# Four slots of half-experts moved from the last group of expert slots to the last but one

### Which function is being tuned?

```python
# x: (16, 256, 256); E = 8 experts, F = 1024, TOPK = 2
gate_probs = softmax(x @ w_gate)
topk_vals, topk_idx = top_k(gate_probs, 2)
...
gu = einsum('bsd,edh->ebsh', x, w_gate_up)      # D -> 2F
g, u = split(gu, 2, axis=-1)
act = silu(g) * u
expert_out = einsum('ebsf,efd->ebsd', act, w_down)   # F -> D
out = x + einsum('bse,ebsd->bsd', gate_probs, expert_out)
```

### Which lines change?

The mixed slots become slots 60 to 63 (MIX = 60), and slots 64 to 67 are plain ones, the last slot of each stream. The tables of slots give the twelfth slot of every stream the numbers 64 to 67. All counts that the scatters signal are shifted, since a mixed slot signals twice. The second half of the fourth mixed slot is loaded after slot 60, where it was loaded after slot 64. The loops of the engines end one group of four slots earlier, and that group is written out. One more table step compares the experts of slots 64 to 67 with the first halves of 60 to 63. The diff, without the constants of some waits:

```diff
@@ -58,6 +58,16 @@
...
 LATE = NSLOT - EARLY
+MIX = NSLOT - 2 * STREAMS
+
+
+def mixed_slot(s):
+    return isinstance(s, int) and MIX <= s < MIX + MIXED
+
+
+def scattered_by(s):
+    return 16 * (s + 1) + (16 * min(max(s - MIX + 1, 0), MIXED) if isinstance(s, int) else 0)
+
 assert MIXED == STREAMS and NSLOT == GROUPS * STREAMS
@@ -584,33 +594,33 @@
...
-                    row = sp.value_load(half_tab[0:1, 0, s - FULL, h:h + 1], min_val=0, max_val=DUMMY)
+                    row = sp.value_load(half_tab[0:1, 0, s - MIX, h:h + 1], min_val=0, max_val=DUMMY)
...
-                sp.dma_start(entry_b[:, s - FULL:s - FULL + 1],
+                sp.dma_start(entry_b[:, s - MIX:s - MIX + 1],
...
-                if isinstance(s, int) and s >= FULL:
-                    return sp.value_load(half_tab[0:1, 1, s - FULL, 0:1], min_val=0, max_val=E - 1)
+                if mixed_slot(s):
+                    return sp.value_load(half_tab[0:1, 1, s - MIX, 0:1], min_val=0, max_val=E - 1)
...
-                if isinstance(s, int) and s >= FULL:
-                    return sp.value_load(half_tab[0:1, 2, s - FULL, 0:1], min_val=0, max_val=1)
+                if mixed_slot(s):
+                    return sp.value_load(half_tab[0:1, 2, s - MIX, 0:1], min_val=0, max_val=1)
...
-                    sp.wait_ge(gu_ps, FP * (FULL + m - 3) + FP)
+                    sp.wait_ge(gu_ps, FP * (MIX + m - 3) + FP)
...
-                    sp.wait_ge(down_ps, FULL + m - 3 + 1)
+                    sp.wait_ge(down_ps, MIX + m - 3 + 1)
@@ -770,10 +780,11 @@
...
             load_second(2)
-            slots(11, GROUPS - 3)
-            for s in range(FULL - 2 * STREAMS, FULL):
+            slots(11, GROUPS - 4)
+            for s in range(MIX - 2 * STREAMS, FULL):
                 slot(s, s % STREAMS, s // STREAMS, True, s + STREAMS < FULL)
-            load_second(3)
+                if s == MIX:
+                    load_second(3)
 
@@ -814,10 +825,12 @@
...
-                nc.gpsimd.iota(to[:, EARLY:FULL].rearrange("a (i j) -> a i j", j=STREAMS),
-                               pattern=[[1, late], [late, STREAMS]], base=0, channel_multiplier=0,
+                nc.gpsimd.iota(to[:, EARLY:MIX].rearrange("a (i j) -> a i j", j=STREAMS),
+                               pattern=[[1, late - 1], [late, STREAMS]], base=0, channel_multiplier=0,
...
-                nc.gpsimd.iota(to[:, FULL:NSLOT], pattern=[[1, MIXED]], base=FULL - EARLY, channel_multiplier=0,
+                nc.gpsimd.iota(to[:, MIX:MIX + MIXED], pattern=[[1, MIXED]], base=FULL - EARLY, channel_multiplier=0,
+                               allow_small_or_imprecise_dtypes=True).then_inc(pool_const, 1)
+                nc.gpsimd.iota(to[:, MIX + MIXED:NSLOT], pattern=[[late, STREAMS]], base=late - 1, channel_multiplier=0,
@@ -977,7 +990,7 @@
...
-                    pool.wait_ge(y_out, 16 * (2 * s - FULL + h))
+                    pool.wait_ge(y_out, scattered_by(s - 1) + 16 * h)
@@ -986,7 +999,7 @@
...
                 if not isinstance(s, int) or s > 0:
-                    pool.wait_ge(y_out, 16 * s)
+                    pool.wait_ge(y_out, scattered_by(s - 1))
                 pool.sem_inc(pool_passed, 1)
@@ -1063,12 +1076,15 @@
...
                 pool.wait_ge(normed_out[p], 16 * (B // 2 + 1))
-            with pool.Fori(2, GROUPS - 1) as g:
+            with pool.Fori(2, GROUPS - 2) as g:
                 for j in range(STREAMS):
...
                     scatter_results(STREAMS * g + j, j, g)
+            for s in range(MIX, MIX + MIXED):
+                gather(s + STREAMS, s % STREAMS, s // STREAMS + 1)
+                scatter_halves(s, s % STREAMS, s // STREAMS)
             for s in range(FULL, NSLOT):
-                scatter_halves(s, s % STREAMS, s // STREAMS)
+                scatter_results(s, s % STREAMS, s // STREAMS)
             pool.wait_ge(y_out, 16 * (NSLOT + MIXED))
@@ -2047,15 +2063,15 @@
...
-                    then(nc.vector.tensor_scalar(is_pair[:], slot_e[:, FULL:NSLOT], float(E - 1), None, ALU.is_le))
-                    then(nc.vector.tensor_tensor(pair_r[:], slot_r2[:, FULL:NSLOT].unsqueeze(2).to_broadcast([1, MIXED, 2]),
+                    then(nc.vector.tensor_scalar(is_pair[:], slot_e[:, MIX:MIX + MIXED], float(E - 1), None, ALU.is_le))
+                    then(nc.vector.tensor_tensor(pair_r[:], slot_r2[:, MIX:MIX + MIXED].unsqueeze(2).to_broadcast([1, MIXED, 2]),
...
-                    then(nc.vector.tensor_tensor(pair_e[:], slot_ec[:, FULL:NSLOT].unsqueeze(2).to_broadcast([1, MIXED, 2]),
+                    then(nc.vector.tensor_tensor(pair_e[:], slot_ec[:, MIX:MIX + MIXED].unsqueeze(2).to_broadcast([1, MIXED, 2]),
@@ -2064,12 +2080,14 @@
...
-                        half_move[:], slot_ec[:, FULL - STREAMS:FULL].unsqueeze(2).to_broadcast([1, MIXED, 2]),
+                        half_move[:], slot_ec[:, MIX - STREAMS:MIX].unsqueeze(2).to_broadcast([1, MIXED, 2]),
...
-                    nc.vector.tensor_tensor(half_tab[:, 2, :, 0], half_last[:, :, 0], slot_ec[:, FULL - STREAMS:FULL],
+                    then(nc.vector.tensor_tensor(slot_tab[:, 2, MIX + MIXED:NSLOT], slot_ec[:, MIX + MIXED:NSLOT],
+                                                 half_last[:, :, 0], ALU.not_equal))
+                    nc.vector.tensor_tensor(half_tab[:, 2, :, 0], half_last[:, :, 0], slot_ec[:, MIX - STREAMS:MIX],
@@ -2078,24 +2096,24 @@
...
-                vec.wait_ge(entry_in[j], 16 * g + (48 if isinstance(s, int) and s >= FULL else 16))
+                vec.wait_ge(entry_in[j], 16 * g + (48 if isinstance(s, int) and s >= MIX else 16))
...
-                    vec.wait_ge(y_out, 16 * (s - STREAMS + 1))
+                    vec.wait_ge(y_out, scattered_by(s - STREAMS))
...
-                if isinstance(s, int) and s >= FULL:
-                    nc.vector.tensor_copy(place_b[:, j:j + 1], entry_b[:, s - FULL:s - FULL + 1, ROW])
+                if mixed_slot(s):
+                    nc.vector.tensor_copy(place_b[:, j:j + 1], entry_b[:, s - MIX:s - MIX + 1, ROW])
...
-                    vec.wait_ge(y_out, 16 * (s - STREAMS + 1))
+                    vec.wait_ge(y_out, scattered_by(s - STREAMS))
@@ -2317,10 +2335,10 @@
...
-            with vec.Fori(2, GROUPS - 2) as g:
+            with vec.Fori(2, GROUPS - 3) as g:
...
-            for s in range(FULL - STREAMS, NSLOT):
+            for s in range(MIX - STREAMS, NSLOT):
@@ -2707,13 +2725,13 @@
...
-                mixed = isinstance(s, int) and s >= FULL
+                mixed = mixed_slot(s)
...
-                    pe.wait_ge(second_in[second_of(s - FULL)], 32 * ((s - FULL) // 3) + 32)
+                    pe.wait_ge(second_in[second_of(s - MIX)], 32 * ((s - MIX) // 3) + 32)
...
-                        for h, w_ in enumerate((wgu_sb[j], wgu_b[second_of(s - FULL)])):
+                        for h, w_ in enumerate((wgu_sb[j], wgu_b[second_of(s - MIX)])):
@@ -2738,12 +2756,12 @@
...
-                mixed = isinstance(s, int) and s >= FULL
+                mixed = mixed_slot(s)
...
-                            for h, w_ in enumerate((wd_sb[j], wd_b[second_of(s - FULL)])):
+                            for h, w_ in enumerate((wd_sb[j], wd_b[second_of(s - MIX)])):
@@ -2927,10 +2945,10 @@
...
-            with pe.Fori(2, GROUPS - 1) as g:
+            with pe.Fori(2, GROUPS - 2) as g:
...
-            for s in range(FULL, NSLOT):
+            for s in range(MIX, NSLOT):
```

More of the change, by code:

```diff
@@ L751, in slot @@
                     sp.wait_ge(row_sb, s + STREAMS + 1)
-                    if isinstance(s, int) and s + 2 * STREAMS >= FULL:
+                    if isinstance(s, int) and mixed_slot(s + 2 * STREAMS):
                         half_entries_at(s + 2 * STREAMS, j)
@@ L830, in _ @@
                            allow_small_or_imprecise_dtypes=True).then_inc(pool_const, 1)
-            pool.wait_ge(pool_const, 17)
+            pool.wait_ge(pool_const, 19)
             nc.gpsimd.affine_select(out=ident[:], in_=ident[:], compare_op=ALU.not_equal, fill=1.0, base=0,
@@ L1313, in result @@
                 if not isinstance(s, int) or s >= STREAMS:
-                    act.wait_ge(y_out, 16 * (s - STREAMS + 1))
+                    act.wait_ge(y_out, scattered_by(s - STREAMS))
                 nc.scalar.activation(y_sb[:, j], down_banks[j % 2][:, 0:D], ACT.Copy, scale=slot_gate[:, j:j + 1]
@@ L1873, in alibi_scale @@
                 vec.wait_ge(slope_loaded, 16)
-                vec.wait_ge(pool_const, 19)
+                vec.wait_ge(pool_const, 21)
                 nc.vector.tensor_scalar(alibi[:], alibi[:], slope_sb[:, 0:1], None, ALU.mult).then_inc(alibi_set, 1)
             def fill_rows():
-                vec.wait_ge(pool_const, 19)
+                vec.wait_ge(pool_const, 21)
                 nc.vector.tensor_copy(next_row[:], region0[:])
@@ L2361, in _ @@
             pe.sem_inc(gate_ps, 1)
-            pe.wait_ge(pool_const, 19)
+            pe.wait_ge(pool_const, 21)
             def weights(n, w):
```

### Where does the old version spend its time?

How to read it: one execution, slowest core, us unless ns; L and a number is a source line. 1 busy time by engine, 2 the same in 40 slices (tenths; PEclk the granted TensorE clock), 3 DMA queues, 4 the chain that set the end, 5 groups by cost and what they waited for, 6 DMA issues and landing times.

```text
span 1079.7 us, 36522 instructions
## 1 busy us (share of the span) xinstructions
PE 1000.5 (93%) x12720; PEld 835.0 (77%) x12720; DVE 642.4 (59%) x2081; ACT 627.4 (58%) x1343; POOL 535.8 (50%) x580
## 2 busy tenths in 40 slices
PE   5689899999999999868979999999999999999994
PEld 4356666666666666535979999999999999999994
DVE  6667788888888877863556444444444444444432
ACT  6589888888889889845343433333334334333331
POOL 6756777777777777523344332232333323323223
PEclk9799999999999999988989999999999999999998
DMA  6855656667666575359743556863654753325641
GB/s 194 265 186 162 158 183 188 195 195 195 195 180 195 155 205 159 118 118 324 162 66 55 120 107 158 270 172 56 171 159 118 215 159 55 52 49 161 204 116 16
DMA packets 146242, 167.67 MB, mean 155 GB/s; under 512 B 75008, under 2 KB 123200, under 8 KB 141824
## 3 DMA queue, kind: packets, MB, share of 16 engines
q1 hardware_dynamic: 130910, 148.66, 46.2%
q0 software_dynamic: 15248, 18.18, 11.1%
q10 hardware_dynamic: 18, 0.01, 0.0%
HBM read 270.75 MB, written 43.07 MB: 291 GB/s over the span
## 4 chain that ended last, share of the span: by engine, by line
PE 70%; DVE 9%; issue 7%; DMA 6%; POOL 3%; ACT 2%; SPq 2%; another core or an unknown queue 1%; DVEq 0%; ACTq 0%; POOLq 0%
PE front L2726 15%; PE t_ring L2726 15%; PE pv L2756 8%; PE s_ring L2756 7%; PE pv L2503 4%; PE front L2344 3%; PE s_ring L2470 3%; PE t_ring L2488 3%; PE front L2353 3%; DMA xn_t<-xn_h 2%; DVE nmax L1564 2%; DMA rows<-normed,row_i 1%; PE front L2403 1%; DVE stats L1473 1%; PE front L2720 1%
## 5 line engine op out<-in xcount | busy, mean ns | idle before, releaser
L991 POOL DMA_INDIRECT out<-y_sb,place_i x64 | 100.6, 1572 | 290.4 <-DVE y_sb L2099 104.7
L2726 PE MATMUL front<-rows_t,wgu_sb 128*128 128x128 f16 x3072 | 195.5, 221 | 3.4 <-issue 1.4
L2726 PE MATMUL t_ring<-rows_t,wgu_sb 128*128 128x128 f16 x3072 | 193.6, 220 | 1.1 <-issue 1.1
L2726 PEld LDWEIGHTS front<-rows_t,wgu_sb 128*128 128x128 f16 x3072 | 184.8, 99 | 7.4 <-issue 3.4
L2726 PEld LDWEIGHTS t_ring<-rows_t,wgu_sb 128*128 128x128 f16 x3072 | 183.3, 98 | 4.5 <-issue 1.7
L1161 ACT ACTIVATE probs_t<-t_ring,mask_bias 128x512 f32<-128x512 f32 x256 | 164.6, 699 | 20.9 <-PE t_ring L2488 17.2
L1564 DVE TENSOR_REDUCE nmax<-s_ring 128x2 f32<-128x512 f32 x256 | 165.5, 684 | 13.3 <-PE s_ring L2470 11.2
L1322 ACT ACTIVATE silu_g<-t_ring 128x256 f32<-128x256 f32 x136 | 51.8, 383 | 156.6 <-PE t_ring L2726 137.0
L1322 ACT ACTIVATE silu_g<-front 128x256 f32<-128x256 f32 x136 | 51.9, 383 | 155.5 <-PE front L2726 143.3
L2106 DVE SCALAR_TENSOR_TENSOR act_t<-t_ring,silu_g 128x256 f32<-128x256 f32 x136 | 57.6, 424 | 140.8 <-ACT silu_g L1322 132.5
L2106 DVE SCALAR_TENSOR_TENSOR act_t<-front,silu_g 128x256 f32<-128x256 f32 x136 | 57.7, 424 | 128.6 <-ACT silu_g L1322 126.6
(11 more groups left out here) (311 smaller groups left out, 1822.1 us busy)
## 6 DMA issues: line engine op xcount, KB each, us to landing
wgu_sb<-gu_split SPq DMA_DIRECT2D x68, 2048.0 KB
wd_sb<-down_split SPq DMA_DIRECT2D x68, 1024.0 KB
w_piece<-in_w_gu SPq DMA_DIRECT2D x32, 512.0 KB
gu_split<-w_halves SPq DMA_DIRECT2D x32, 512.0 KB, 3.9
w_piece<-in_w_down SPq DMA_DIRECT2D x16, 512.0 KB
down_split<-w_halves SPq DMA_DIRECT2D x16, 512.0 KB, 4.4
x_in<-in_x SPq DMA_DIRECT2D x16, 256.0 KB, 2.9
ctx_in<-in_ctx_t_in SPq DMA_DIRECT2D x16, 256.0 KB, 3.1
```

What stands on the lines that cost most here:

```text
L2726: o = nc.tensor.matmul(gu_ring[f][:, part * SLOT:(part + 1) * SLOT], wgu_sb[j][:, w, at:at + P], rows_t[:, j, NC * r + c], start=(i == 0), ...
```

### What were the times without the change?

| | us |
|---|---|
| median of 3 runs | 1078.82 (1077.17 to 1079.0) |
| the profiled execution | 1081.5 |
| its span | 1079.7 |
| TensorE matmul busy | 1000.5 (93%) |
| VectorE busy | 642.4 (59%) |
| ScalarE busy | 627.4 (58%) |
| GpSimd busy | 535.8 (50%) |
| TensorE's waits from 700 us on | 1.2 in all |
| 1020 to 1024 us | TensorE busy 4.00, DMA 340 GB/s |
| 1012 to 1032 us | DMA 307 to 406 GB/s |
| first and last matmul of the mixed slots' gate/up | 1027.7 and about 1063.5 |
| last result (slot 67, VectorE) | starts at 1066.9, takes 0.48 |

### What happened to the run time?

The kernel needs nearly the same time, 0.32% less.

| | before | after |
|---|---|---|
| median of 22 runs each, us | 1077.16 (1071.05 to 1081.04) | 1073.51 (1068.38 to 1078.44) |
| ratio | | 0.9968, 95% interval 0.9956 to 0.9980 |
| span of the profiled execution, us | 1079.7 | 1067.5 |

A forecast was written before the change was run, and what follows sets the result against it. TensorE was taken to bound the slots where the change acts, with no gain there; the scatter queue sets the end. 1078.8 us less 4.3 us gives 1074.5 us, added table steps may cost 0.2 us; predicted 1074.6 us, range 1072.8 to 1077.6.

The forecast's parts named there:

- The time: Whole kernel: 1078.8 us less 4.3 us on the path that sets the end gives 1074.5 us; predicted 1074.6 us.
- The end: Scatters of slots 66 and 67: one 128-row scatter per slot, the last landed near 1072.4 instead of 1076.65 us, 4.3 us less.
- The last scatter was to start about 0.8 us after the result starts: Slot 67: result written at 1066.9 us, queue blocked by slot 66 until 1067.4 us, scatter starts near 1067.7 us.
- a 128-row scatter was charged 4.7 - 3.3 = 1.4 us more than one of 64: Final scatters: a 128-row scatter takes 4.7 us from start to the next one's start; 64-row ones are 3.3 us apart.
- the scatters before the change were 3.3 us apart: End of the kernel before: after slot 66's scatter at 1062.69 us, three more 64-row scatters follow, 3.3 us apart.
- The four mixed slots cost TensorE the same wherever they stand: TensorE, the bounding engine: moving the four mixed slots gives nothing there.
- One or two more loads of 3 MB: Expert weights: streams go into the mixed group and out again, so one or two more loads of 3 MB.
- Scatters slow down beside a load: Mixed slots under a load burst: two halves per slot take up to 20 us in 9 us of work, gathers behind them.
- this would not reach TensorE: Gathers three slots ahead and results held four deep give about 25 us reserve, so no wait of TensorE expected.
- the forecast's way to 1082 us: Halves' scatters under the second burst delay gathers of slots 65 and 66; TensorE stands some 8 us once; slower: chance 0.07.

### Why was the prediction right, and where a step was off?

The main cause is the end. Before, slots 66 and 67 were mixed and were scattered in four 64-row scatters, each issued only when the one before had landed. They ran 10.7 us from the first start to the last, and the last one started 6.40 us after the result of slot 67. With plain slots at the end there are two 128-row scatters, 4.5 us apart, and the last starts 1.65 us after that result. Two runs isolate it: the old order with whole scatters for these two slots took 0.9942 of the time before (0.9921 to 0.9962), and the new order with halves for them took 1.0009 (0.9992 to 1.0027).

- The time. 1074.5 to 1074.6 us was forecast from 1078.8 us, that is 4.2 to 4.3 us less. Measured are 1073.51 us against 1077.16 us by 22 runs each, a ratio of 0.9968, or 3.4 us less (2.2 to 4.7). Direction and mechanism held, the size was 0.8 us too large.
- The end was forecast 4.3 us shorter: from the start of slot 67's result to the end of the span it went from 12.75 to 8.70 us, 4.05 us. Two errors nearly cancel, so that the size of this term came out close is in part luck. The last scatter was to start about 0.8 us after the result starts; it took 1.65 us, because slot 66's scatter starts 1.28 us after its own result starts, where the forecast kept the 0.74 us of the half scatter, and slot 67's result comes 0.84 us closer behind it. The 0.54 us more go with the increment of a counter that stands ahead of every plain scatter: five scatters with it started 1.28 to 1.30 us after their result, eleven without it 0.74 to 0.76 us. And a 128-row scatter was charged 4.7 - 3.3 = 1.4 us more than one of 64; from the start of the last scatter to the end of the span it is 1067.5 - 1060.45 = 7.05 us against 6.35, 0.7 us more. The spacing of two scatters holds GpSimd's own part of the next one too, so it isn't the landing time of the last. That the scatters before the change were 3.3 us apart was also read too evenly: they were 3.37, 3.98 and 3.31 us apart.
- "The four mixed slots cost TensorE the same wherever they stand" was wrong by 0.6 us. Without gaps TensorE takes 69.97 us from the start of slot 60 to the result of slot 67 in the old order and 70.57 us in the new one. Behind the mixed group the last mixed down projections stand between gate/up steps of slot 64, and these steps start 2.22, 2.23 and 2.10 us apart instead of 2.0 us. A further 0.24 to 1.06 us are gaps in that stretch in three traces; with the loads for slots 64 to 67 left out there were none, in one trace. Against the one profile of the kernel before, which is itself 1.0 us longer here than the other two of its order (70.97 us, with a step 0.42 us longer by a gap and a last result 0.5 us later), the kernel after takes 71.63 us, 0.66 us more. End and stretch together give -4.05 + 0.66 = -3.4 us, the measured gain; how much of it another pair of profiles would put down to gaps is open.
- One or two more loads of 3 MB were expected; there were none. Both profiles count 130910 packets and 148.66 MB on the hardware queue. Probably the estimate counted the streams that leave the mixed group, but not those that enter it with one change less; no run shows it load by load.
- Scatters slow down beside a load, as forecast: one 64-row half took 8.6 us to land, where 3.4 to 3.9 us are usual. That this would not reach TensorE was right: the transpositions of the rows of slots 65 and 66 were issued at 1021.24 and 1029.42 us, and these slots start at 1032.7 and 1040.7 us. So the forecast's way to 1082 us, gathers held back until TensorE stands for 8 us, did not come.
- Why a scatter of half the rows isn't half as long: 3.3 to 3.8 us for 64 rows and 4.5 us for 128 from start to start. The Trainium skill, "DMA: Bandwidth & Descriptors", section "Anatomy of one DMA — SWDGE (gpsimd) path", puts most of a fixed cost of about 2 us down to the confirmation that the last byte has landed. The trace agrees as far as it goes: 1.56 us of a scatter are GpSimd's, the next one starts 3 us later, and doubling the rows adds only about 1 us. No trace here separates the confirmation from the transfer. The same page, in "Rules for kernel authors", says that a row must not stand twice in one scatter with addition, since only one addend lands. No run here shows that on the chip; it is why a mixed slot, where both experts may hold the same token, needs two scatters at all.

### What carries over to other kernels?

Where transfers wait for each other, count the transfers in the queue behind the last computation, not the last one alone: with slot 67's pair merged into one, its scatter still started 3.4 us after its result, where 0.76 us is possible, held by the pair of slot 66. Work that needs more of them is better placed a few steps ahead of the end, where a half that took 8.6 us to land cost TensorE nothing. The distance must let the queue catch up: in one run of the new order, without a counter's increment ahead of the last four scatters, they still followed each other at 4.4 to 4.5 us down to the last. Ask also what the change of neighbours costs the bounding engine at the new place: here 0.6 us for the extra seam from mixed to plain slots and up to 1 us of gaps, against a gain of 3.4 us. Merging the scatters of the last two slots at the old place gave more, 6.2 us (4.1 to 8.5), but it needs rows that don't repeat, which these inputs give in these two slots and others need not.

### What did the runs show of the hardware that was not expected?

- A step that is 0.2 to 0.8 us longer than its neighbours, with a gap ahead of one and the same matmul (the 48th of the third gate/up step of slot 63), in all three traces of the new order with loads, none in the one without them. The profile shows nothing that TensorE waited for; the source is open.
- Steps of 24 matmuls of 128x128x128 take 1.34 us in a row of plain slots, but 1.45 us behind the down projections of the mixed slots, which use tiles of 128x64.
- GpSimd starts a scatter 0.74 to 0.76 us after its result starts, but 1.28 to 1.30 us after it where a semaphore increment stands between the wait and the scatter. After a landing it starts 0.71 us later, 0.75 us with the increment, and only 0.27 us where the scatter is the second half of its slot.
- The last scatter starts 6.35 and 6.6 us (64 rows, two traces) or 6.9 to 7.1 us (128 rows, five traces) before the end of the span, although the next one in a queue can start 3.3 to 4.5 us after it.
